# Chebyshev neighbour sums as one-pass products of exact counts and split rows, and a new order in the front block

## The chip, the cores and the metric

The kernel runs on one core of one Trainium2 chip. The metric is device microseconds of one execution, taken as the median of several runs.

## The reference, cut to what matters

Four graph layers run one after the other over 1024 nodes with 512 features and 17408 edges: a graph convolution, an equivariant tensor product, a Chebyshev layer of two convolutions and two relational layers. The change touches the Chebyshev layer:

```
deg  = segment_sum(1, src);  dinv = where(deg > 0, rsqrt(max(deg, 1)), 0)
norm = -dinv[src] * dinv[dst]
prop(h) = segment_sum(h[src] * norm, dst)
conv(x) = x @ W0 + prop(x) @ W1 + b
```

The kernel computes `prop(x) @ W1` as minus `dinv` times (counts transposed times (`dinv` times (`x @ W1`))), where `counts[s, d]` is the number of edges from node s to node d, a matrix of 1024 x 1024 that it builds itself. The first convolution is followed by a layer norm with gamma and beta and a leaky relu, the second by a residual and a layer norm with relu.

## The kernel before

The kernel is written block after block. At the end of a block all engines meet, so what is last in it (a DMA that SyncE waits for, too) holds all of them. Nodes are tiled into 8 tiles of 128 (`BINS`), features into 4 (`KT`). Nothing is planned at run time: each engine runs its list of instructions in the written order, and semaphores tie them together.

**Front block.** The edges (136 columns of 128, 17 groups of 8) get a place by destination and are scattered to HBM as slots: GpSimd issues the 136 scatters (L367), 8 to a group, and after group `ROOT_AT` takes the power -0.5 for the first layer norm (L372). TensorE runs the edge network on the groups, two to a round, and between its steps it takes the slot codes that VectorE has made (`route`, 5 codes at a time, 20 to a round, L641). VectorE makes the codes of a group in `codes(g)`, at most 12 codes ahead of TensorE; after `codes(5)` it waits for `rooted` (the power), makes `shift` (L479) and goes on with `codes(6)`, whose first code is number 48. Then come the counts: in two halves of 512 columns, TensorE multiplies one-hot tiles (L722). VectorE makes the source one-hots in a ring of 4 sets of 4 tiles (L525) and, where `by_dve(g)` says so, the destination one-hots of 8 tiles (L513); ScalarE makes the other destination one-hots and some source ones. The last act of SyncE in this block is to read 8 words of each of 19456 slots back (`v.meta`, 32 bytes each), and it waits for them (L325, L326).

**Tensor product block.** Its SyncE queue ends with the loads of the four Chebyshev weights (L1067).

**Chebyshev block** (`cheb_block`). For each of two convolutions:

- TensorE projects 8 tiles, 4 matmuls each, into banks `t % 4` (L1447). ScalarE scales each with `dinv` into `h` (L1426), and TensorE may take the bank of tile t - 4 after that (`scaled`).
- When all 8 are scaled, for each tile t: 4 matmuls with W0 (L1457), 8 matmuls of 128 x 128 counts with 128 x 512 rows `h` (L1459), and the transposes of tile t - 1 (L799). VectorE turns each tile's sums into rows and their norm (L1403 to L1419), with the power on GpSimd (L778), ScalarE copies the transposes out.
- VectorE starts the block with `list_pairs`, 39 steps, three of them large (L1370, L1372, L1373), that order the pairs of tiles for the relational layers, in the room of `basis`. GpSimd copies the listed slots' words between its powers of the first convolution. SyncE waits for the list, then loads `basis` and `loop_w` for the relational layer.

All matmuls on float32 tiles appear in the trace as two records each. Matmuls on `fp32r` tiles (L967, L968: the sums of the first layer, made of exact counts and of rows split into a rounded high part and the rest) appear as one record each.

Of the kernel before, what the change touches and what calls it, by code (L numbers as in the profile page):

```python
# [57 lines left out]
def build_program(nc, a, out):  # L58
# [9 lines left out]
    with ExitStack() as ctx:  # L68
# [7 lines left out]
        x = sb("x_rows", [P, BINS, D])  # L76
        h = sb("h_rows", [P, BINS, D])
        hT = sb("h_cols", [P, KT, N])
        by_src = sb("counts_by_src", [P, BINS, N])
        by_dst = sb("counts_by_dst", [P, BINS, N])  # L80
# [37 lines left out]
        v.by_src = by_src  # L118
        v.by_dst = by_dst
# [15 lines left out]
        v.up = sb("w_up", [P, 2, P])  # L135
        v.w4 = sb("w_mlp4", [P, D])
        v.wo = sb("w_out", [P, 2, 2, P])
        v.tp_weights = sem("tp_weights")
        v.weights_in = weights_in
# [8 lines left out]

        v.basis = sb("basis", [P, z.BASES, KT, D])
# [6 lines left out]
        v.list_hot = sb("list_hot", [P, TILES, 2])  # L156
        v.loop_w = sb("loop_w", [P, KT, D])
# [21 lines left out]
def front_block(nc, a, v):  # L179
# [21 lines left out]
    ROOT_AT = 1  # L201
    NORM_AT = 4
    with nc.cleanup_on_exit(), ExitStack() as c:
# [62 lines left out]
        def payload_parts(j, n):  # L266
# [13 lines left out]
        src_set, src_set_act, dst_set_dve, dst_set_act, hot_used, half_summed, kept_dve, kept_act, meta_in = (  # L280
            sem(n) for n in ("src_set", "src_set_act", "dst_set_dve", "dst_set_act", "hot_used", "half_summed", "kept_dve", "kept_act", "meta_in"))

        def by_dve(g):
            return g == 0 or g % 3 == 1
# [12 lines left out]
        def _(sp):  # L297
# [26 lines left out]
            with nc.allow_non_contiguous_dma(reason="slot meta"):  # L324
                sp.dma_start(v.meta[:], v.slots[0:TILES * P, 0:8].rearrange("(t p) r -> p t r", p=P)).then_inc(meta_in, 16)  # L325
            sp.wait_ge(meta_in, 16)  # L326
# [48 lines left out]
        def _(dve):  # L375
# [169 lines left out]
        def _(act):  # L545
# [56 lines left out]
            def src_hots(t):  # L602
# [3 lines left out]
                away = far[t // 6 % 2].rearrange("p t n -> p (t n)")[:, 0:HALF]  # L606
# [383 lines left out]
def tensor_product_block(nc, a, v):  # L990
# [7 lines left out]
    with nc.cleanup_on_exit(), ExitStack() as c:  # L998
# [49 lines left out]
        def _(sp):  # L1048
# [226 lines left out]
def cheb_block(nc, a, v):  # L1275
# [6 lines left out]
    x, h, hT, ps, by_src = v.x, v.h, v.hT, v.ps, v.by_src  # L1282
    r = v.by_dst[:, :, 0:D]
    with nc.cleanup_on_exit(), ExitStack() as c:  # L1284
# [3 lines left out]
        list_no = c.enter_context(nc.sbuf_tensor("list_no", [P, v.PAIRS], F32))  # L1288
# [5 lines left out]
        spare = room[:, v.PAIRS * v.PAIRS:]  # L1294
# [3 lines left out]
        low_i = c.enter_context(nc.sbuf_tensor("low_i", [P, BINS], I32))  # L1298
        list_step, list_no_set, table_set, parked = (nc.alloc_semaphore(name=f"cheb_{n}") for n in ("list_step", "list_no_set", "table_set", "parked"))
# [6 lines left out]
        def _(sp):  # L1306
# [15 lines left out]
        @blk.gpsimd  # L1322
        def _(pool):
            pool.iota(list_no[:], pattern=[[1, v.PAIRS]], base=0, channel_multiplier=0,
                      allow_small_or_imprecise_dtypes=True).then_inc(list_no_set, 1)
            pool.wait_ge(list_step, LIST_STEPS)
# [429 lines left out]
```

## Time and profile before

| what | value |
|---|---|
| time, median of 3 runs | 1544.18 us (1543.93 to 1545.69) |
| profiled execution, its own time | 1544.6 us |
| its span | 1542.9 us |
| TensorE matmul busy | 1432.1 us, 93% |
| VectorE busy | 1014.6 us, 66% |
| ScalarE busy | 588.5 us, 38% |
| GpSimd busy | 838.0 us, 54% |
| mean granted TensorE clock | 0.976 |

Times in the rows are microseconds from the start of the span. In the profile PE is TensorE, PEld its weight loads, DVE VectorE, ACT ScalarE, POOL GpSimd and SP SyncE; a q behind a name is the sequencer. The front block runs to 242, the first layer to about 330, the tensor product to 732, the Chebyshev block to 978, the relational layers to the end. The share of busy time says little here: the block structure makes it a question of which engine is last in each block, and of what TensorE does without a pause.

### The profile page before, as it was taken

What the parts mean: (1) busy time and instruction counts of PE and PEld (TensorE: products, weight loads), DVE (VectorE), ACT (ScalarE), POOL (GpSimd) and SP (SyncE); (2) the same over time, 40 slices, a digit from 0 to 9 for tenths busy, and PEclk for the clock granted to TensorE, in tenths of its full rate; (3) what the DMA queues carried; (4) which work ended last, traced back from release to release, by engine and by line L of the source; (5) the groups of instructions that cost most, each with busy time, mean ns of one, the idle gap of its engine ahead of it and who ended that gap; (6) DMA issues with size and microseconds to landing.
All of it is one profiled execution on the core that took longest, in us unless ns stands there. A gap on an engine that the chain in (4) does not pass through costs nothing. (4 is left out here: it accounts for less than half of the span.)

```text
span 1542.9 us, 19652 instructions
## 1 busy us (share of the span) xinstructions
PE 1432.1 (93%) x5458; PEld 778.4 (50%) x5458; DVE 1014.6 (66%) x1982; ACT 588.5 (38%) x1475; POOL 838.0 (54%) x1001
## 2 busy tenths in 40 slices
PE   5987697979999999997999899899999989999997
PEld 3873234656666666666444344344344444444443
DVE  8868995539888888885844122389843438995344
ACT  2457683347777777773100101453100025320000
POOL 3777761237777777761044000255777725477774
PEclk9999998989999999999999999999999989999999
DMA  7000014034444444452810000048987732697786
GB/s 272 22 27 27 27 31 30 15 107 123 123 124 124 124 124 124 124 142 76 323 66 0 0 21 28 7 164 284 346 303 210 209 86 109 219 344 241 210 264 178
DMA packets 141179, 207.55 MB, mean 135 GB/s; under 512 B 72768, under 2 KB 74304, under 8 KB 141120
## 3 DMA queue, kind: packets, MB, share of 16 engines
q0 software_dynamic: 40352, 123.02, 26.8%
q1 hardware_dynamic: 100448, 83.73, 17.2%
q8 instruction: 31, 0.51, 0.1%
q14 instruction: 28, 0.23, 0.0%
q10 hardware_dynamic: 320, 0.07, 0.0%
HBM read 147.83 MB, written 58.93 MB: 134 GB/s over the span
## 5 line engine op out<-in xcount | busy, mean ns | idle before, releaser
L1622 DVE SCALAR_TENSOR_TENSOR counts_by_dst<-ps,comp,counts_by_dst 128x512 f32<-128x512 f32 x336 | 222.3, 744 | 32.4 <-ACT counts_by_src L1668 30.8
L1709 PE MATMUL ps<-basis,h_cols 128*128 128x512 f32 x512 | 223.8, 600 | 1.5 <-PEq L1284 1.5
L1183 ACT ACTIVATE hot_y<-hot,slot 128x128 f32<-128x128 f32 x600 | 182.5, 387 | 0.1
L1080 POOL DMA_INDIRECT h_cols<-up_table,nodes x150 | 145.4, 969 | 43.4 <-issue 21.9
L1245 PEld LDWEIGHTS ps<-hot_y,msg 128*128 128x128 f32 x1200 | 157.6, 197 | 21.2 <-issue 1.4
L778 POOL TENSOR_TENSOR rstd<-rstd,minus_half 128x1 f32<-128x1 f32 x32 | 17.4, 542 | 274.9 <-DVE rstd L769 274.9
L1709 PEld LDWEIGHTS ps<-basis,h_cols 128*128 128x128 f32 x512 | 98.5, 193 | 125.0 <-issue 121.7
L1245 PE MATMUL ps<-hot_y,msg 128*128 128x128 f32 x1200 | 160.1, 277 | 0.0
L1131 DVE TENSOR_TENSOR counts_by_dst<-counts_by_dst,ps 128x1024 f32 x76 | 92.8, 1221 | 49.2 <-PE ps L1247 49.0
L1247 PE MATMUL ps<-hot_y,msg 128*128 128x384 f32 x300 | 122.3, 489 | 0.0
L1577 POOL DMA_INDIRECT counts_by_src<-rel_table,list_rows x96 | 91.2, 950 | 55.3 <-DMA rel_table<-counts_by_dst 27.3
L1088 POOL TENSOR_TENSOR vector_y<-h_cols,slot 128x768 f32<-128x768 f32 x75 | 110.9, 1479 | 3.6 <-DMA h_cols<-up_table,nodes 2.1
L1459 PE MATMUL ps<-h_rows,counts_by_src 128*128 128x512 f32 x256 | 112.5, 592 | 0.0
L1659 ACT ACTIVATE counts_by_dst<-ps,comp 128x512 f32<-128x512 f32 x128 | 75.8, 703 | 91.3 <-PE ps L1709 69.7
L1572 POOL TENSOR_TENSOR counts_by_dst<-counts_by_dst,counts_by_src 128x512 f32<-128x512 f32 x48 | 59.7, 1272 | 84.1 <-ACT counts_by_src L1668 84.1
L367 POOL DMA_INDIRECT edge_slots<-payload_rest,pos_i x80 | 83.3, 1042 | 24.4 <-issue 24.4
L525 DVE TENSOR_SCALAR hot_room<-node_no,src_f 128x512 bf16<-128x512 f16 x279 | 88.2, 392 | 6.1 <-PE ps L722 6.1
L367 POOL DMA_INDIRECT edge_slots<-counts_by_dst,pos_i x56 | 65.0, 1161 | 38.2 <-DVE payload_rest L449 21.6
L1230 PE MATMUL ps<-w_mlp,hidT 64*128 64x512 f32 x300 | 85.2, 646 | 0.2 <-ACT hidT L1161 0.2
L1577 POOL DMA_INDIRECT weights<-rel_table,list_rows x76 | 72.4, 952 | 23.1 <-issue 19.8
L1629 DVE TENSOR_SCALAR hot<-iota,list_hot 128x128 f32<-128x128 f32 x120 | 43.6, 373 | 60.8 <-PE ps L1735 60.8
L1459 PEld LDWEIGHTS ps<-h_rows,counts_by_src 128*128 128x128 f32 x256 | 48.6, 190 | 61.2 <-issue 61.2
(307 smaller groups left out, 2566.2 us busy)
## 6 DMA issues: line engine op xcount, KB each, us to landing
rel_table<-counts_by_dst SPq DMA_DIRECT2D x16, 1024.0 KB, 6.1
rel_table<-counts_by_dst SPq DMA_DIRECT2D x8, 1280.0 KB, 6.5
rel_table<-counts_by_src SPq DMA_DIRECT2D x4, 2048.0 KB
basis<-in_L_gnn_basis SPq DMA_DIRECT2D x8, 1024.0 KB, 11.3
rel_table<-counts_by_dst SPq DMA_DIRECT2D x8, 768.0 KB, 3.5
edge_slots<-zeros SPq DMA_DIRECT2D x10, 512.0 KB, 4.7
hidden<-edge_slots SPq DMA_DIRECT2D x76, 64.0 KB
weights<-in_L_gnn_W SPq DMA_DIRECT2D x4, 1024.0 KB, 10.4
```

The source lines that it names most:

```text
L367: pool.indirect_dma_start(out=v.slots, out_offset=bass.IndirectOffsetOnAxis(ap=pos_i[:, j:j + 1], axis=0), in_=payload_parts(j, 1)[0][1].r ...
L525: dve.tensor_scalar(src_hot[at % HOT_RING][:, k, :], node_no[:, half * HALF:(half + 1) * HALF], src_f[:, t:t + 1], None, ALU.is_equal).the ...
L1080: pool.indirect_dma_start(out=G[:, r, q, :], out_offset=None, in_=v.up_table, in_offset=bass.IndirectOffsetOnAxis(ap=nodes[r][:, q:q + 1], ...
L1088: pool.tensor_tensor(vector_y[r % 2][:], G[:, r, :, P:4 * P].rearrange("p q (m n) -> p q m n", n=P), slot[r][:, :, 5:8].unsqueeze(3).to_br ...
L1131: dve.tensor_tensor(dst, dst, acc_banks(b).rearrange("p a n -> p (a n)").unsqueeze(1), ALU.add).then_inc(added, 1)
L1183: last = act.activation(hot_y[b][:, q, m, :], hot[r][:, q, :], ACT.Copy, scale=slot[r][:, q, 4 + m:5 + m])
L1245: pe.matmul(A[:, k * P:(k + 1) * P], m[:, k, :], hy[:, 0, :], start=first and k == 0, stop=lastq, skip_group_check=True)
L1247: last = pe.matmul(B[:, P:4 * P], m[:, 5, :], hy[:, 1:4, :], start=False, stop=lastq, skip_group_check=True)
L1459: last = pe.matmul(ps[:, g + 1, :], by_src[:, m, t * P:(t + 1) * P], h[:, m, :], start=(m == 0), stop=(m == BINS - 1))
L1577: pool.indirect_dma_start(out=gathered(pair, q), out_offset=None, in_=table, in_offset=bass.IndirectOffsetOnAxis(ap=v.list_rows[:, 2 * pai ...
L1622: dve.scalar_tensor_tensor(row, ps[:, 4 * (t % 2) + b, :], comp[:, layer, k:k + 1], row, ALU.mult, ALU.add).then_inc(dve_mix, 1)
L1709: last = pe.matmul(ps[:, 4 * (t % 2) + b, :], hT[:, k, t * P:(t + 1) * P], basis[:, b, k, :], start=(k == 0), stop=(k == KT - 1))
```

## The change

In the Chebyshev block the tiles get second names of type `fp32r` in the same room (`twin`). ScalarE rounds each tile of counts (`rounded`), VectorE takes the difference (`rest`, bf16) and its row sum, and ScalarE writes the rounded counts over the old ones (`counts`). Rows whose rest isn't zero are marked; there are at most 4 (`FEW`). A column order of the marked rows is made with a triangle matmul, and `pick` matrices gather their rests (`few_counts`) and their rows (`few_high`, `few_low`). The scaled projections are split into `high` (ScalarE, rounded) and `low_rows` (VectorE, the rest). A tile's sum is then 8 x 2 products of `fp32r` and 2 products of 4 rows, instead of 8 float32 ones.

The list of pairs is cut in two. `list_order` runs in the first convolution's projections, behind the fourth tile; the three large steps and `list_words` run at the head of the second convolution, between the `low_part`s. So the load of `basis` and GpSimd's copies (now 3 lists to a tile in the second convolution) come later. SyncE writes the first contents of half of `rel_table` from `weights`, and loads `loop_w` behind the parked rows.

In the front block, `ROOT_AT` goes from 1 to 2, `by_dve` picks groups 0, 1, 5, 9, 13 and 17 (6) instead of 0, 1, 4, 7, 10, 13 and 16 (7), VectorE waits for the ring of sets once in two sets, for one set more, and the read of `meta` and its wait leave the block: the read is issued at the end of the tensor product, ahead of the weights.

```
-    ROOT_AT = 1
+    ROOT_AT = 2
...
         def by_dve(g):
-            return g == 0 or g % 3 == 1
+            return g < 2 or g % 4 == 1
...
-                sp.dma_start(v.meta[:], v.slots[0:TILES * P, 0:8].rearrange("(t p) r -> p t r", p=P)).then_inc(meta_in, 16)
-            sp.wait_ge(meta_in, 16)
...
-                if at >= HOT_RING:
-                    dve.wait_ge(hot_used, at - HOT_RING + 1)
+                if at >= HOT_RING and at % 2 == 0:
+                    dve.wait_ge(hot_used, at - HOT_RING + 2)
...
-                away = far[t // 6 % 2].rearrange("p t n -> p (t n)")[:, 0:HALF]
+                away = far[(made + t // 6) % 2].rearrange("p t n -> p (t n)")[:, 0:HALF]
...
             for r in range(TAIL, RING):
                 sp.wait_ge(slot_in[r], 32 * (LAST + 1))
+            with nc.allow_non_contiguous_dma(reason="slot meta"):
+                sp.dma_start(v.meta[:], v.slots[0:v.TILES * P, 0:8].rearrange("(t p) r -> p t r", p=P)).then_inc(v.meta_in, 16)
             for n, name in enumerate(("L2_gnn_W1_0", "L2_gnn_W1_1", "L2_gnn_W2_0", "L2_gnn_W2_1")):
                 sp.dma_start(v.weights[:, n], a[name].rearrange("(k p) n -> p k n", p=P)).then_inc(v.weights_in[n], 16)
...
+        high = v.h_exact
+        low_rows = [v.loop_exact[:, t, :] for t in range(KT)] + [v.by_dst_exact[:, t, D:2 * D] for t in range(KT, BINS)]
+        counts = v.by_src_exact
+        rest = v.basis[:].rearrange("p b k n -> p (b k n)")[:, 0:BINS * N // 2].bitcast(BF16).rearrange("p (m n) -> p m n", n=N)
+        rounded = v.basis_exact[:].rearrange("p b k n -> p (b k n)")[:, BINS * N // 2:BINS * N // 2 + 2 * N].rearrange("p (b n) -> p b n", n=N)
...
+            for n in range(2):
+                sp.wait_ge(v.weights_in[n], 32 if n == 0 else 16)
             for t in range(BINS // 2, BINS):
-                sp.dma_start(table_rows[t], by_src[:, :, 0:D]).then_inc(table_set, 16)
+                sp.dma_start(table_rows[t], v.weights[:, 0:2].rearrange("p b k n -> p (b k) n")).then_inc(table_set, 16)
             sp.wait_ge(list_step, LIST_STEPS)
             load_relational(sp, a, v, 0)
-            load_loop(sp, a, v, 0)
             sp.wait_ge(table_set, 16 * BINS // 2)
             for t in range(BINS):
                 sp.wait_ge(row_step, 2 * (BINS + t + 1))
                 sp.dma_start(v.x_parked[t * P:(t + 1) * P, :], x[:, t, :]).then_inc(parked, 16)
+            load_loop(sp, a, v, 0)
             sp.wait_ge(parked, 16 * BINS)
...
-            tile_roots_pool(pool, v, 2 * BINS, norm_step, rooted, copy_list, v.PAIRS // LIST_SET)
+            lists = v.PAIRS // LIST_SET
+            per = -(-lists // BINS)
+            for u in range(2 * BINS):
+                t = u % BINS
+                pool.wait_ge(norm_step, 3 * u + 3)
+                pool.tensor_tensor(v.rstd[:, t:t + 1], v.rstd[:, t:t + 1], v.minus_half[:, 0:1], ALU.pow).then_inc(rooted, 1)
+                if u == BINS:
+                    pool.wait_ge(list_step, LIST_STEPS)
+                    pool.wait_ge(v.meta_in, 16)
+                if u >= BINS:
+                    for k in range(t * per, min(lists, (t + 1) * per)):
+                        copy_list(k)
 
...
+            def low_part(conv, t):
+                dve.wait_ge(high_set, conv * BINS + t + 1)
+                dve.scalar_tensor_tensor(low_rows[t], ps[:, t % 4, :], v.dinv_cheb[:, t:t + 1], high[:, t, :].bitcast(F32),
+                                         ALU.mult, ALU.subtract).then_inc(scaled, 1)
+
+            for m in range(BINS):
+                dve.wait_ge(rounded_set, m + 1)
+                dve.scalar_tensor_tensor(rest[:, m, :], by_src[:, m, :], 1.0, rounded[:, m % 2, :].bitcast(F32), ALU.mult, ALU.subtract,
+                                         accum_out=rest_sum[:, m:m + 1]).then_inc(rest_set, 1)
+                low_part(0, m)
+                if m == 3:
+                    list_order()
+            dve.wait_ge(rest_set, BINS)
+            dve.tensor_scalar(marked, rest_sum, 0.0, None, ALU.not_equal).then_inc(few_step, 1)
+            dve.wait_ge(few_step, 1)
+            dve.tensor_reduce(marked_total, marked, AX.X, ALU.add).then_inc(few_total, 1)
+            dve.wait_ge(few_made, 3)
+            dve.tensor_tensor_scan(seen_few, ones_few, marked, 0.0, ALU.mult, ALU.add).then_inc(few_step, 1)
+            dve.wait_ge(before_ready, 1)
+            dve.tensor_copy(before_few, ps[:, 4, 0:1]).then_inc(few_step, 1)
+            dve.wait_ge(few_step, 3)
+            dve.scalar_tensor_tensor(rank_few, seen_few, before_few[:, 0:1], marked, ALU.add, ALU.mult).then_inc(few_step, 1)
+            dve.wait_ge(few_step, 4)
+            for out_ in (pick, pick_b):
+                dve.tensor_tensor(out_[:], rank_few.unsqueeze(2).to_broadcast([P, BINS, FEW]),
+                                  v.iota1[:, 0:FEW].unsqueeze(1).to_broadcast([P, BINS, FEW]), ALU.is_equal).then_inc(picked, 1)
             dve.wait_ge(affine_in, 64)
             for t in range(BINS):
...
+                if conv == 1:
+                    dve.wait_ge(few_kept, 2)
+                    list_places()
+                    low_part(1, 0)
+                    low_part(1, 1)
+                    list_codes()
+                    low_part(1, 2)
+                    low_part(1, 3)
+                    list_sums()
+                    low_part(1, 4)
+                    list_words()
+                    for t in range(5, BINS):
+                        low_part(1, t)
...
+                    if conv == 0:
+                        act.activation(rounded[:, t % 2, :], by_src[:, t, :], ACT.Copy).then_inc(rounded_set, 1)
                     act.wait_ge(projected, conv * BINS + t + 1)
-                    act.activation(h[:, t, :], ps[:, t % 4, :], ACT.Copy, scale=v.dinv_cheb[:, t:t + 1]).then_inc(scaled, 1)
+                    act.activation(high[:, t, :], ps[:, t % 4, :], ACT.Copy, scale=v.dinv_cheb[:, t:t + 1]).then_inc(high_set, 1)
+                    if conv == 0:
+                        act.wait_ge(rest_set, t + 1)
+                        act.wait_ge(rounded_set, t + 1)
+                        act.activation(counts[:, t, :], rounded[:, t % 2, :].bitcast(F32), ACT.Copy).then_inc(exact_set, 1)
+                if conv == 0:
+                    for n in range(2):
+                        act.wait_ge(few_summed, n + 1)
+                        act.activation(few_counts[:, n * D:(n + 1) * D], ps[0:FEW, 6 + n, :], ACT.Copy).then_inc(few_kept, 1)
+                for n, few in enumerate((few_high, few_low)):
+                    act.wait_ge(rows_few, 2 * conv + n + 1)
+                    act.activation(few, ps[0:FEW, 4 + n, :], ACT.Copy).then_inc(rows_few_kept, 1)
                 for t in range(BINS + 1):
...
+                if conv == 0:
+                    pe.wait_ge(few_total, 1)
+                    pe.wait_ge(few_made, 3)
+                    pe.matmul(ps[:, 4, 0:1], before_m, marked_total, start=True, stop=True).then_inc(before_ready, 1)
+                    pe.wait_ge(picked, 2)
+                    for n in range(2):
+                        for m in range(BINS):
+                            last = pe.matmul(ps[0:FEW, 6 + n, :], pick_b[:, m, :], rest[:, m, n * D:(n + 1) * D], start=(m == 0), stop=(m == BINS - 1))
+                        last.then_inc(few_summed, 1)
+                else:
+                    pe.wait_ge(kept, BINS)
                 pe.wait_ge(scaled, base + BINS)
+                for n in range(2):
+                    for m in range(BINS):
+                        last = pe.matmul(ps[0:FEW, 4 + n, :], pick[:, m, :], high[:, m, :] if n == 0 else low_rows[m], start=(m == 0), stop=(m == BINS - 1))
+                    last.then_inc(rows_few, 1)
+                pe.wait_ge(exact_set, BINS)
...
-                            last = pe.matmul(ps[:, g + 1, :], by_src[:, m, t * P:(t + 1) * P], h[:, m, :], start=(m == 0), stop=(m == BINS - 1))
+                            pe.matmul(ps[:, g + 1, :], counts[:, m, t * P:(t + 1) * P], high[:, m, :], start=(m == 0), stop=False)
+                            pe.matmul(ps[:, g + 1, :], counts[:, m, t * P:(t + 1) * P], low_rows[m], start=False, stop=False)
+                        if t == 0:
+                            pe.wait_ge(few_kept, 2)
+                            pe.wait_ge(rows_few_kept, 2 * conv + 2)
+                        pe.matmul(ps[:, g + 1, :], few_counts[:, t * P:(t + 1) * P], few_high, start=False, stop=False)
+                        last = pe.matmul(ps[:, g + 1, :], few_counts[:, t * P:(t + 1) * P], few_low, start=False, stop=True)
                         last.then_inc(summed, 1)
```

Left out of it are the declarations of rooms and semaphores, and `list_order`, whose steps are the first 19 of `list_pairs` unchanged. `list_places`, `list_codes`, `list_sums` are its three large steps (L1370, L1372, L1373), `list_words` the rest.

## Rows read from the trace of the kernel before

**Rows 1.** PE matmuls of the first layer, in order of time: start us, busy us.

```profile
285.99 0.39 PE L967 MATMUL ps<-rows_high,adj 128*128 128x512 f32 x1
...
293.04 0.39 PE L968 MATMUL ps<-rows_low,adj 128*128 128x512 f32 x1
```

**Rows 2.** Its weight loads, all engines in order of time.

```profile
285.99 0.19 PEld L968 LDWEIGHTS ps<-rows_low,adj 128*128 128x128 f32 x1
```

**Rows 3.** PE in the Chebyshev block, in order of time.

```profile
732.06 30.44 PE L1447 MATMUL ps<-weights,h_cols 128*128 128x512 f32 x64 [2.15 <-PEq L998]
763.38 3.67 PE L1457 MATMUL ps<-weights,h_cols 128*128 128x512 f32 x8 [0.87 <-ACT h_rows L1426]
766.88 7.03 PE L1459 MATMUL ps<-h_rows,counts_by_src 128*128 128x512 f32 x16
773.75 3.60 PE L1457 MATMUL ps<-weights,h_cols 128*128 128x512 f32 x8
...
848.49 0.60 PE L799 MATMUL ps<-ident,counts_by_dst 128*128 128x128 f32 x4
854.83 1.09 PE L799 MATMUL ps<-ident,counts_by_dst 128*128 128x128 f32 x4 [5.74 <-DVE counts_by_dst L1419]
855.71 30.00 PE L1447 MATMUL ps<-weights,h_cols 128*128 128x512 f32 x64
886.58 3.67 PE L1457 MATMUL ps<-weights,h_cols 128*128 128x512 f32 x8 [0.87 <-ACT h_rows L1426]
```

**Rows 4.** DVE at the head of the Chebyshev block, in order of time.

```profile
732.27 0.20 DVE L1350 CAST basis<-tile_bin 128x76 f32<-128x76 int32 x1 [4.42 <-POOL list_no L1324]
...
739.29 6.18 DVE L1370 TENSOR_TENSOR basis<-basis,list_no 128x5776 f32<-128x5776 f32 x1
...
757.91 0.20 DVE L1374 CAST code_i<-code_f 128x76 int32<-128x76 f32 x1
...
761.78 4.91 DVE L1393 TENSOR_TENSOR x_rows<-x_rows,counts_by_dst 128x512 f32<-128x512 f32 x8
```

**Rows 5.** Groups by form: line, engine, operation, out<-in, count | busy us, mean ns | idle before.

```profile
L1426 ACT ACTIVATE h_rows<-ps,dinv_cheb 128x512 f32<-128x512 f32 x16 | 11.0, 688 | 51.5 <-PE ps L1447 51.5
...
L867 DVE SCALAR_TENSOR_TENSOR adj<-adj,diagonal 128x1024 fp32r<-128x1024 f32 x8 | 9.8, 1224 | 0.3
...
L903 ACT ACTIVATE counts_by_src<-ps 128x1024 f32<-128x1024 f32 x8 | 8.1, 1022 | 11.8 <-PE ps L949 11.8
...
L513 DVE TENSOR_TENSOR counts_by_src<-place_no,dst_h 128x1024 bf16<-128x1024 f16 x6 | 7.3, 1212 | 0.0
...
L1403 DVE SCALAR_TENSOR_TENSOR counts_by_dst<-ps,ndinv_cheb,counts_by_dst 128x512 f32<-128x512 f32 x8 | 6.0, 751 | 40.0 <-PE ps L1459 40.0
```

**Rows 6.** One stretch: length, busy of each engine (x instructions), PEclk, DMA share, GB/s.

```profile
189.00:192.00 3.00, 3.00 (x8) 0.84 (x6) 1.56 (x3) 0.00 (x0) 2.39 (x3) 0.50 0.11 37
```

**Rows 7.** POOL in the front block, in order of time.

```profile
51.91 0.97 POOL L367 DMA_INDIRECT edge_slots<-counts_by_dst,pos_i  x1 [0.31 <-issue]
57.12 2.82 POOL L372 TENSOR_TENSOR rstd<-rstd,minus_half 128x8 f32<-128x8 f32 x1 [4.24 <-DVE rstd L736]
```

**Rows 8.** DVE in the front block, in order of time.

```profile
60.33 0.17 DVE L479 SCALAR_TENSOR_TENSOR shift<-moments,rstd 128x8 f32<-128x8 f32 x1
...
135.32 5.10 DVE L525 TENSOR_SCALAR hot_room<-node_no,src_f 128x512 bf16<-128x512 f16 x16 [2.35 <-PE ps L722]
...
231.63 2.48 DVE L542 COPY counts_by_dst<-ps 128x512 f32<-128x512 f32 x4 [1.70 <-PE ps L725]
```

**Rows 9.** PE in the front block, codes 48 and 49.

```profile
62.56 0.68 PE L641 MATMUL ps<-hot_room 128*128 128x152 f32 x4
```

**Rows 10.** PE between the halves and at the end of the front block.

```profile
188.82 3.59 PE L701 MATMUL ps<-zero_b 128*128 128x512 bf16 x8 [3.43 <-DVE counts_by_dst L536]
...
242.14 3.65 PE L949 MATMUL ps<-ident,counts_by_dst 128*128 128x128 f32 x16 [10.54 <-PEq L203]
```

**Rows 11.** Waits of the SP queue: total us, times, longest.

```profile
SPq L203 <- DMA slot_meta<-edge_slots: 12.6, 1, 12.6
```

More of the change, by code:

```diff
@@ L76, in build_program, with twin @@
         x = sb("x_rows", [P, BINS, D])
+        def twin(name, shape):
+            with nc.sbuf_tensor(name, shape, F32R) as room:
+                return room
+        h_exact = twin("h_exact", [P, BINS, D])
         h = sb("h_rows", [P, BINS, D])
         hT = sb("h_cols", [P, KT, N])
+        by_src_exact = twin("by_src_exact", [P, BINS, N])
         by_src = sb("counts_by_src", [P, BINS, N])
+        by_dst_exact = twin("by_dst_exact", [P, BINS, N])
         by_dst = sb("counts_by_dst", [P, BINS, N])
@@ L1282, in cheb_block @@
     x, h, hT, ps, by_src = v.x, v.h, v.hT, v.ps, v.by_src
+    FEW = 4
+    assert (z.E // (1 << 12)) <= FEW
     r = v.by_dst[:, :, 0:D]
@@ L1293, in cheb_block @@
         ranked = room[:, 0:v.PAIRS * v.PAIRS].rearrange("p (j k) -> p j k", k=v.PAIRS)
-        spare = room[:, v.PAIRS * v.PAIRS:]
+        spare = room[:, BINS * N // 2 + 2 * N:]
+        assert v.PAIRS * v.PAIRS <= BINS * N // 2 + 2 * N
         ones_pairs, low, low_seen, high_rank, pair_code, pair_rank = (spare[:, n * v.PAIRS:(n + 1) * v.PAIRS] for n in range(6))
@@ L1298, in cheb_block, with tmp @@
         low_i = c.enter_context(nc.sbuf_tensor("low_i", [P, BINS], I32))
+        high = v.h_exact
[3 more added lines that the diff above has]
+        rounded = v.basis_exact[:].rearrange("p b k n -> p (b k n)")[:, BINS * N // 2:BINS * N // 2 + 2 * N].rearrange("p (b n) -> p b n", n=N)
+        def tmp(name, shape, dt=F32):
+            return c.enter_context(nc.sbuf_tensor("few_" + name, shape, dt))
+        before_m = v.up[:, 0, :]
+        rest_sum, marked, seen_few, rank_few, ones_few = (v.up[:, 1, n * BINS:(n + 1) * BINS] for n in range(5))
+        marked_total, before_few = (v.up[:, 1, 5 * BINS + n:5 * BINS + n + 1] for n in range(2))
+        list_no = v.up[:, 1, 6 * BINS:6 * BINS + v.PAIRS]
+        pick = tmp("pick", [P, BINS, FEW], F32R)
+        pick_b = tmp("pick_b", [P, BINS, FEW], BF16)
+        few_counts = tmp("counts", [FEW, N], F32R)
+        few_high = v.w4_exact[0:FEW, :]
+        few_low = v.wo_exact[0:FEW].rearrange("p a q n -> p (a q n)")
+        (rounded_set, rest_set, exact_set, high_set, few_step, few_made, few_total, before_ready, picked, few_summed, few_kept, rows_few, rows_few_kept) = (
+            nc.alloc_semaphore(name=f"cheb_{n}") for n in (
+                "rounded_set", "rest_set", "exact_set", "high_set", "few_step", "few_made", "few_total", "before_ready", "picked", "few_summed",
+                "few_kept", "rows_few", "rows_few_kept"))
         list_step, list_no_set, table_set, parked = (nc.alloc_semaphore(name=f"cheb_{n}") for n in ("list_step", "list_no_set", "table_set", "parked"))
@@ L1323, in _ @@
         def _(pool):
-            pool.iota(list_no[:], pattern=[[1, v.PAIRS]], base=0, channel_multiplier=0,
+            pool.iota(list_no, pattern=[[1, v.PAIRS]], base=0, channel_multiplier=0,
                       allow_small_or_imprecise_dtypes=True).then_inc(list_no_set, 1)
-            pool.wait_ge(list_step, LIST_STEPS)
+            pool.memset(ones_few, 1.0).then_inc(few_made, 1)
+            pool.memset(before_m, 1.0).then_inc(few_made, 1)
+            pool.wait_ge(few_made, 2)
+            pool.affine_select(out=before_m, in_=before_m, compare_op=ALU.is_gt, fill=0.0, base=0,
+                               pattern=[[1, P]], channel_multiplier=-1).then_inc(few_made, 1)
             first = [pool.alloc_register(f"list_first{k}") for k in range(LIST_SET)]
@@ L1346, in step, with list_order @@
                 dve.wait_ge(list_step, steps[0])
-            def list_pairs():
+            def list_order():
                 dve.wait_ge(list_no_set, 1)
                 step(dve.tensor_copy(low[:], v.tile_bin[:, 1:v.PAIRS + 1]))
-                step(dve.scalar_tensor_tensor(pair_code, list_no[:], float(BINS), low, ALU.mult, ALU.add))
+                step(dve.scalar_tensor_tensor(pair_code, list_no, float(BINS), low, ALU.mult, ALU.add))
                 step(dve.tensor_copy(low_i[:], v.group_total[:].rearrange("p (b h) -> p b h", h=2)[:, :, 0]))
@@ L1369, in list_pairs, with list_places, list_codes, list_sums @@
                 step(dve.tensor_tensor(pair_rank, high_rank, low_seen, ALU.add))
+            def list_places():
                 step(dve.tensor_tensor(ranked, pair_rank.unsqueeze(1).to_broadcast([P, v.PAIRS, v.PAIRS]),
[L1371 removed]
+                                       list_no.unsqueeze(2).to_broadcast([P, v.PAIRS, v.PAIRS]), ALU.is_equal))
+            def list_codes():
                 step(dve.tensor_tensor(ranked, ranked, pair_code.unsqueeze(1).to_broadcast([P, v.PAIRS, v.PAIRS]), ALU.mult))
+            def list_sums():
                 step(dve.tensor_reduce(code_f[:, 0:v.PAIRS], ranked, AX.X, ALU.add))
+            def list_words():
                 step(dve.tensor_copy(code_i[:], code_f[:, 0:v.PAIRS]))
```

20 lines of the change are left out of this document (11 added, 9 removed).

## The prediction

> **What bounds the kernel.** I read the page first: TensorE matmuls fill 93% of the span, so the question is where TensorE waits and what its work costs per product. Then the order of TensorE's instructions in the Chebyshev block. Its neighbour sums are 8 float32 products a tile: from 766.88 to 773.75, so 0.859 us a product and 6.87 a tile; four products with W0 take 3.43 and the transposes 0.44. That is 10.74 us a tile, 85.1 us from 763.38 to 848.49, without a pause [rows 3]. Each convolution starts with 8 projections, 30 us, in which VectorE and ScalarE have little to do but in the first the list. TensorE is the bound of both loops. At the end of the front block nothing computes from 234.1 (231.63 + 2.48) to 242.14: TensorE stands 10.54 us, and SyncE is in its wait for the read of `meta`, 12.6 us [rows 8, 10, 11].
>
> **The products.** What `fp32r` costs with exact counts and split rows is shown in the first layer: from 285.99 to 293.04 there are 31 starts, 0.227 us each [rows 1]. A tile of the new sum is 16 + 2 = 18 of them, 4.09 us instead of 6.87. The two products of 4 rows have 512 columns too, and I take the same pace. The tile falls from 10.74 to 7.96, and a convolution's loop by 8 x 2.78 = 22.3 us. VectorE's chain for a tile of the first convolution is about 6.3 us (848.49, where the last sums end, to 854.83, where its rows are transposed) [rows 3]; TensorE leaves it 7.5 between the sums of two tiles, so TensorE stays the bound. GpSimd's copies are hidden behind the second loop.
>
> The weight load of each product is 0.19 us long and starts with the matmul before it [rows 1, 2]. Here a rule of the Trainium skill speaks against the change ("TensorE: Matmul & The Clock Gate", section on packing small matmuls): weight loads overlap running matmuls only where the row group differs, and here each uses all rows. By it each one-pass product would pay its load in full; that is a rival below. The trace disagrees for this very form, since a start every 0.227 us leaves no room for 0.19 of load.
>
> **Head of the first convolution.** Here the change adds a chain. The prices: ScalarE 1.02 us for 128 x 1024 (L903, about 0.95 when one follows another), 0.69 for a scaled tile (L1426); VectorE 1.22 for `rest` (L867) and 0.75 for `low_part` (L1403) [rows 5]. The first four tiles go at TensorE's pace of 3.43; `high` of tile 3 starts near 748.8 (732.06 + 4 x 3.43 + 2.9 for the cold start), `low_part` ends near 750.3. Then comes `list_order`, 7.0 us (732.27 to 739.29) [rows 4], up to 757.3. Behind it, each tile is a ring between two engines: rounded 1.0, `rest` 1.25, `counts` 0.95, so 3.3 us with waits. `rest` of tile 4 ends at 758.6, of tile 7 at 768.5, `low_part` 7 at 769.2. Eight small steps (about 0.2 each) and one small float32 matmul with its wait follow: `pick` is ready near 771.3. TensorE had ended its projections at 762.5, so it stands 8.9 us. Then 16 bf16 products (0.216 each at full clock by my estimate, just under the 0.227) and 16 of `fp32r` (3.63).
>
> The clock comes on top. After 3.43 us without a matmul, 8 bf16 products took 3.59 us, 0.45 each, with a granted clock of 0.50, the 1.2 GHz level [rows 6, 10]. The 64 records of the two projections took 30.4 and 30.0 instead of 27.5 (32 x 0.859), so a cold start costs 2.5 to 2.9 [rows 3]. I add 2.9. So the loop starts at 771.4 + 3.5 + 2.9 + 3.6 = 781.4 instead of 763.4: 18.0 us later. The bias adds (4.91 [rows 4]) behind `pick` end long before the first sum. First convolution: -22.3 + 18.0 = **-4.3 us**. If the products of 4 columns do not bring the clock back, the 32 run at 0.45: 4 to 5 us more. If the list steps overlap better, 3 us less.
>
> **Head of the second convolution.** Counted from 854.7, when VectorE is free: three steps of 6.2, `list_words` 3.85 (757.91 to 761.78) [rows 4] and eight `low_part`s of 0.75 are 28.5 us, and `low_part` 0 and 1 wait for projections that start cold (1.4 and 2.6 us). With small gaps the last ends at 32.9; TensorE's projections end at 31.0 and its loop before started at 886.58, which is 31.9 [rows 3]. The banks come free in time (projection 7 needs `low_part` 3, at 19.7). 16 products more are 3.6: the loop starts at 36.6, 4.7 later. TensorE's pause of 1.9 lies between 0.87, which cost next to nothing (3.67 for the next 8 records instead of 3.60), and the 3.43 that halved the clock; I take no loss and keep 2.5 for the range. Second convolution: -22.3 + 4.7 = **-17.6 us**. The load of `basis` now goes out about 30 us into this convolution, with 60 us of sums to hide 4 MB and two small loads; the table's first contents go out at the same time as before. The slot read takes 12.6 in SyncE's wait [rows 11] and now stands ahead of the weights, 42 us before they are needed. I cost these at nothing; without that cover the read would cost its 12.6.
>
> **The front block.** The read leaves: the last copies end at 234.1, and if I allow 1.1 for the meeting of the engines TensorE starts at 235.2, not 242.14: **-6.9**.
>
> `ROOT_AT` = 2 moves the power behind the third group of scatters. GpSimd's last scatter of group 1 starts at 51.91, the next could start at 53.2. Eight, each 0.97 and a gap of 0.30 and now and then longer, take to 63.8, the power 2.82 [rows 7]: 66.6. VectorE, which went on at 60.33, stands until then, 6.3 us, with `codes(6)` behind it [rows 8]. TensorE took codes 48 and 49 at 62.56 with no pause before them [rows 9]; they would be ready at 68.4. So what is late next is TensorE, by 5.9 us, and everything in its order with it; VectorE is ahead of TensorE in this stage, not behind it, so this is not made good. A pause of that length halves the clock: another 2.3. Together **+8.2**. The scatters end 4 us earlier, which helps nobody once the read is gone.
>
> The rest is small. One group of destination one-hots fewer on VectorE, 1.13 (1.21 in a row of its like, with overlap [rows 5]). The coarser wait lets VectorE start again one set of 1.0 us later at 135.32 [rows 8], where it is the bound, and likewise in the second half. Together **+0.9**; from 0 to 2.
>
> **Sum.** -4.3 - 17.6 - 6.9 + 8.2 + 0.9 = -19.7 us. Against the profiled execution's own 1544.6 (span 1542.9) that is 1524.9; it lies 0.4 above the median of 1544.18, so I say **1524.5 us**. The part's own range is 1519 to 1530. Differences below 0.2%, 3 us, can't be told from none.
>
> **Rivals.**
>
> 1. The power costs nothing (0.16). If scatters run faster while VectorE stands, or TensorE has slack behind code 48, the 8.2 fall away: 1516. Against it: TensorE has no idle time before 62.56 and few pauses after.
> 2. The 4-column products keep the clock at half, or the second pause does too (0.16). 5 to 7 us more: 1531. No row shows a product of this shape.
> 3. Weight loads aren't hidden (0.02). 320 products of `fp32r` at 0.19 more and 16 of bf16 at 0.1 are 62 us: 1587, slower than before. It decides from 0.06 us extra for each product (19.7 / 320). Rows 1 and 2 speak against it.
> 4. The ring at the first head is much worse, or a DMA moved late (weights, `basis`) holds a block: 15 us and more, so no change or somewhat slower: 1540 to 1550 (0.06). It needs the head of the first convolution at twice its 18 us.
> 5. My forecast, both losses and both gains as sized: 0.60.
>
> **Numbers.** The range 1513 to 1533 takes in cases 1, 2 and 5 with the bounds of their terms, and leaves 0.15 outside with what is beyond them. Faster by over 0.2%: 0.93; within: 0.03; slower: 0.04.
>
> **What would show it.** Of the changed kernel: sums of a tile about 4.1 us and tiles of 7.96 in both loops; a pause of TensorE of about 9 us ahead of the `pick` products, with low clock behind it; the second loop 36 to 37 us after the last rows of the first; TensorE at work 1 us after the last copies of the front block; and in it a pause of about 6 us near 63, with GpSimd's power near 64 to 67. The forecast is wrong if the pace of the 18 products is not 0.227, if TensorE doesn't stand near 63, or if the loops turn out bound by VectorE.

## The result and the profile after

The changed kernel takes **1523.6 us** (median of 4 runs, 1522.5 to 1526.26) against 1544.06 (4 runs, 1542.47 to 1545.69): ratio 0.9868, 95% interval 0.9855 to 0.9882. Forecast were 1524.5 us and a range of 1513 to 1533. The profiled execution took 1526.26 us with a span of 1524.5, so it lies 2.7 above its median; on spans the change is 18.4 us (1542.9 to 1524.5), on medians 20.5. The number was right. Several of its terms were not, and their errors nearly cancelled.

The span falls into three parts, cut where TensorE starts the first layer, the Chebyshev block and the relational block. These are TensorE's instructions in order of time in the changed kernel (start us, busy us), to be held against [rows 3, 10]:

```profile
241.28 3.45 PE L958 MATMUL ps<-ident,counts_by_dst 128*128 128x128 f32 x16 [3.55 <-PEq L215]
...
731.04 30.38 PE L1557 MATMUL ps<-weights,h_cols 128*128 128x512 f32 x64 [2.16 <-PEq L1007]
768.30 0.56 PE L1563 MATMUL ps<-w_up 128*128 128x1 f32 x2 [6.88 <-issue]
769.70 5.71 PE L1567 MATMUL ps<-basis,few_pick_b 128*4 128x512 bf16 x16 [0.84 <-DVE few_pick_b L1473]
775.34 2.02 PE L1574 MATMUL ps<-h_exact,few_pick 128*4 128x512 f32 x8
779.04 3.60 PE L1583 MATMUL ps<-weights,h_cols 128*128 128x512 f32 x8
...
851.32 1.09 PE L808 MATMUL ps<-ident,counts_by_dst 128*128 128x128 f32 x4 [5.58 <-DVE counts_by_dst L1516]
...
883.33 2.01 PE L1574 MATMUL ps<-h_exact,few_pick 128*4 128x512 f32 x8 [1.66 <-DVE by_dst_exact L1451]
...
887.00 3.60 PE L1583 MATMUL ps<-weights,h_cols 128*128 128x512 f32 x8
...
957.56 1.09 PE L808 MATMUL ps<-ident,counts_by_dst 128*128 128x128 f32 x4 [3.87 <-ACT counts_by_dst L801]
960.20 2.04 PE L1841 MATMUL ps<-basis,h_cols 128*128 128x512 f32 x2 [1.54 <-PEq L1297]
```

The kernel before starts its relational block here:

```profile
978.66 31.74 PE L1709 MATMUL ps<-basis,h_cols 128*128 128x512 f32 x68 [1.47 <-PEq L1284]
```

The front block gives 0.86 us (241.28 against 242.14) where a loss of 2.2 was forecast. The Chebyshev block is 229.16 us long (731.04 to 960.20) and was 246.60 (732.06 to 978.66): -17.4 where -21.9 was forecast. From the relational block to the end, by the profiled executions' own times, both take 566 us (1526.26 - 960.20 and 1544.6 - 978.66). So the front was 3.1 better than forecast and the block 4.5 worse.

The head of the first convolution is easy to see: TensorE stands 6.88 us, then 0.84 more, and the first loop starts 48.0 us after the block (779.04 - 731.04) instead of 31.3. These are stretches of 2 us of the changed kernel: length, busy of PE, PEld, DVE, ACT, POOL, then the granted clock, DMA share and GB/s.

```profile
762.00:764.00 2.00, 0.00 (x0) 0.00 (x0) 1.28 (x3) 1.27 (x3) 0.00 (x0) 0.93 0.00 0
764.00:766.00 2.00, 0.00 (x0) 0.00 (x0) 0.62 (x1) 2.00 (x3) 0.00 (x0) 0.50 0.00 0
...
772.00:774.00 2.00, 2.00 (x6) 0.58 (x5) 2.00 (x5) 0.59 (x1) 0.00 (x0) 0.51 0.00 0
774.00:776.00 2.00, 2.00 (x10) 0.64 (x9) 0.46 (x1) 0.55 (x1) 0.00 (x0) 1.00 0.00 0
```

The clock falls to its 1.2 GHz level in the pause and is back at 1.00 from 774, while the products of 4 columns still run (they end near 779). The 16 bf16 products take 5.71 us; at full clock, in a kernel below, they take 3.62.

A tile is 8.36 us long in the loops, not 7.96. This is the end of one, matmuls first:

```profile
803.74 3.60 PE L1583 MATMUL ps<-weights,h_cols 128*128 128x512 f32 x8
...
810.41 0.40 PE L1585 MATMUL ps<-h_exact,by_src_exact 128*128 128x512 f32 x1
810.65 0.40 PE L1586 MATMUL ps<-by_dst_exact,by_src_exact 128*128 128x512 f32 x1
810.98 0.49 PE L1590 MATMUL ps<-w_exact,few_counts 4*128 4x512 f32 x1
811.31 0.39 PE L1591 MATMUL ps<-wo_exact,few_counts 4*128 4x512 f32 x1
811.64 0.66 PE L808 MATMUL ps<-ident,counts_by_dst 128*128 128x128 f32 x4
812.13 1.45 PE L1583 MATMUL ps<-weights,h_cols 128*128 128x512 f32 x3
```

and its weight loads:

```profile
810.19 0.19 PEld L1585 LDWEIGHTS ps<-h_exact,by_src_exact 128*128 128x128 f32 x1
810.42 0.19 PEld L1586 LDWEIGHTS ps<-by_dst_exact,by_src_exact 128*128 128x128 f32 x1
810.98 0.18 PEld L1590 LDWEIGHTS ps<-w_exact,few_counts 4*128 4x128 f32 x1 [0.37 <-issue]
811.08 0.19 PEld L1591 LDWEIGHTS ps<-wo_exact,few_counts 4*128 4x128 f32 x1
811.63 0.42 PEld L808 LDWEIGHTS ps<-ident,counts_by_dst 128*128 128x128 f32 x4 [0.37 <-issue]
```

Among the products of 128 rows a start follows every 0.23 us, and each load begins with the product before it. The load of the first 4-row product doesn't: it begins at 810.98, with its own product, after 0.37 us without a load. The load for the transposes, which goes back to 128 rows, does the same. The load of the second 4-row product starts 0.10 us after the product before it (811.08 against 810.98). From 810.65 there are three steps of 0.33.

### The profile page after: what moved, and what is told of

It is laid out like the page before. It is cut to its first block and busy times, and to the rows that moved or that the text cites. A ratio compares the mean times of both kernels' runs of the same rounds, so it can differ in the third digit from the quotient of the medians.

```text
span 1524.5 us, 19896 instructions
## 1 busy us (share of the span) xinstructions
PE 1406.5 (92%) x5533; PEld 787.4 (52%) x5540; DVE 1037.5 (68%) x2020; ACT 610.4 (40%) x1506; POOL 829.7 (54%) x1004
## 3 DMA queue, kind: packets, MB, share of 16 engines
q1 hardware_dynamic: 100448, 83.73, 17.4%
## 5 line engine op out<-in xcount | busy, mean ns | idle before, releaser
L1382 POOL TENSOR_TENSOR rstd<-rstd,minus_half 128x1 f32<-128x1 f32 x16 | 8.6, 540 | 190.3 <-DVE rstd L778 190.3
L1709 POOL DMA_INDIRECT weights<-rel_table,list_rows x76 | 72.2, 951 | 23.1 <-issue 18.9
L1709 POOL DMA_INDIRECT counts_by_dst<-rel_table,list_rows x64 | 60.9, 951 | 25.6 <-issue 17.4
L731 PE MATMUL ps<-hot_room,counts_by_src 128*128 128x512 bf16 x252 | 62.0, 380 | 11.3 <-DVE hot_room L534 8.9
```

What stands on the lines that cost most here:

```text
L1709: pool.indirect_dma_start(out=gathered(pair, q), out_offset=None, in_=table, in_offset=bass.IndirectOffsetOnAxis(ap=v.list_rows[:, 2 * pai ...
```

## The experiments

Eight kernels were run. The power's place in both kernels, the slot read moved, and the list behind the picks ran beside the kernel before at 1543.81 us (median of 17 runs); both front edits, the Chebyshev part alone, both repairs and the rows of zeros ran beside it at 1543.25 (15 runs).

Starts of a stage are read from one profiled execution of each kernel, and those scatter too. Three of the kernels below have the same front block (`ROOT_AT` 1 in the changed kernel), and their first layer starts at 235.81, 234.88 and 234.42. So 1.4 us there can't be told from none.

### The power's place, in the changed kernel

```
-    ROOT_AT = 2
+    ROOT_AT = 1
```

> The changed kernel with ROOT_AT = 1 again. Theory (VectorE stands 6.8 us for the power, TensorE 6.3 us at code 48, plus a cold clock of 2.3 us): 8 us faster than the changed kernel, near 1515.5 us, and no pause of TensorE at code 48. Rival (the pause is made good later, or the earlier end of the scatters carries the block): within 2 us of the changed kernel, 1522 to 1525 us.

Measured: **1517.67 us** (1516.94 to 1518.19), ratio 0.9836 (0.982 to 0.9851), 5.9 below the changed kernel. TensorE in order of time around code 48, first in the changed kernel:

```profile
68.58 1.38 PE L650 MATMUL ps<-hot_room 128*128 128x152 f32 x4 [6.33 <-DVE hot_room L478]
69.75 3.62 PE L681 MATMUL ps<-h_rows,w 128*128 128x512 f32 x4
...
74.99 1.04 PE L686 MATMUL ps<-ident,h_rows 128*128 128x128 f32 x8
```

and then with `ROOT_AT` at 1:

```profile
62.27 0.68 PE L650 MATMUL ps<-hot_room 128*128 128x152 f32 x4
62.79 1.88 PE L681 MATMUL ps<-h_rows,w 128*128 128x512 f32 x4
...
65.80 1.04 PE L686 MATMUL ps<-ident,h_rows 128*128 128x128 f32 x8
```

The pause of 6.33 us is there (5.9 forecast), and at 74.99 against 65.80 TensorE is 9.19 late (8.2 forecast): 6.31 by the pause and 2.88 by the clock, seen in the four products of 128 x 512 that take 3.62 instead of 1.88. But at the first layer the difference is only 5.47 (241.28 against 235.81). So 3.7 us were made good on the way, which the prediction had ruled out. The two kernels' destination one-hots of the second half, on VectorE, show where most of it was. The changed kernel:

```profile
202.71 33.18 DVE L534 TENSOR_SCALAR hot_room<-node_no,src_f 128x512 bf16<-128x512 f16 x113 [3.46 <-PE ps L731]
```

With `ROOT_AT` at 1:

```profile
195.52 35.09 DVE L534 TENSOR_SCALAR hot_room<-node_no,src_f 128x512 bf16<-128x512 f16 x113 [4.07 <-PE ps L731]
```

The same 113 instructions take 1.9 us less. That recurs in the other kernels' traces: 33.2 to 33.3 us for the 113 in all four with the power at 2, 35.0 to 35.3 in the three with it at 1 whose row holds 113. GpSimd's last scatter starts at 221.70 in the changed kernel:

```profile
221.70 0.97 POOL L376 DMA_INDIRECT edge_slots<-payload_rest,pos_i  x1 [0.30 <-issue]
```

and at 225.35 in the other:

```profile
225.35 0.97 POOL L376 DMA_INDIRECT edge_slots<-payload_rest,pos_i  x1 [0.30 <-issue]
```

While scatters run, VectorE does 23 one-hots in 7 us, 0.30 each; in the 4 us from 226 on, with none (in the other kernel the last ends at 226.3), 16, which is 0.25 each, in both kernels. These are stretches of the changed kernel: length, busy of VectorE (x instructions), granted clock, DMA share, GB/s.

```profile
204.00:211.00 7.00, 7.00 (x23) 1.00 0.10 32
226.00:230.00 4.00, 4.00 (x16) 1.00 0.00 0
```

A rival is that the scatters' traffic slows VectorE, and not GpSimd at work on them. The next kernel's trace speaks against it: there the read of the slots is under way, with 54 GB/s instead of some 32 and no scatter, and VectorE keeps the faster pace.

```profile
230.00:234.00 4.00, 4.00 (x17) 1.00 1.87 54
```

Earlier scatters leave VectorE 9 us more at the faster pace (221.7 + 1 to 236 against 226.3 to 230.6). That the faster pace comes from the scatters' absence is read from these traces; no run changed the scatters alone. Of the other 1.8 us, 1.4 lie at the start of the one-hot stage: there 8 products take 2.92 us with `ROOT_AT` at 1, where the granted clock falls to half, against 7 in 1.67 in the changed kernel.

### The power's place, in the kernel before

```
-    ROOT_AT = 1
+    ROOT_AT = 2
```

> The kernel before with ROOT_AT = 2 alone. Theory: TensorE loses 8 us near 63 as in the changed kernel, but the scatters end 4 us earlier, so the read of the slots ends near 237; the block ends when the last copies do, near 242, so the time moves by only 0 to +1.5 us (1544 to 1546 us) and the wait at the block's end turns from the read to the copies. Rival (the pause isn't there without the rest of the new order): 4 us faster, since the scatters and so the read end earlier.

Measured: 1543.18 us (1540.79 to 1547.68, 12 runs), ratio 1.0003 (0.9992 to 1.0014): **no difference**. The pause at code 48 is there, 5.06 us. Yet TensorE starts the first layer at

```profile
240.76 1.94 PE L949 MATMUL ps<-ident,counts_by_dst 128*128 128x128 f32 x16 [3.57 <-PEq L203]
```

no later than before (242.14; the 1.4 us between them are within the scatter of starts). Its pause is 3.57 instead of 10.54: the scatters ended 4.1 us earlier (last start 221.62, before 225.73), the read of `meta` began earlier, and its wait of 12.5 us was over when the last copies ended.

### The slot read moved, in the kernel before

```
-            with nc.allow_non_contiguous_dma(reason="slot meta"):
-                sp.dma_start(v.meta[:], v.slots[0:TILES * P, 0:8].rearrange("(t p) r -> p t r", p=P)).then_inc(meta_in, 16)
-            sp.wait_ge(meta_in, 16)
...
+            with nc.allow_non_contiguous_dma(reason="slot meta"):
+                sp.dma_start(v.meta[:], v.slots[0:v.TILES * P, 0:8].rearrange("(t p) r -> p t r", p=P)).then_inc(v.meta_in, 16)
             for n, name in enumerate(("L2_gnn_W1_0",
...
+            pool.wait_ge(v.meta_in, 16)
```

> The kernel before with the read of the slots moved out of the front block and nothing else. Theory: 6.9 us faster, near 1537 us; TensorE starts 1 us after the last copies. Rival (the read delays the weights or the last gathers where it now stands): 0 to 4 us faster.

Measured: **1536.47 us** (1535.94 to 1538.79, 6 runs), 7.3 below the median beside it, while the ratio over the pairs says less, 0.9963 (0.9948 to 0.9977). In the trace the gain is the forecast one, 242.14 - 235.17 = 6.97 us:

```profile
235.17 3.65 PE L947 MATMUL ps<-ident,counts_by_dst 128*128 128x128 f32 x16 [3.77 <-PEq L204]
```

### Both front edits, in the kernel before

The two edits above together.

> The kernel before with both front edits together: the slot read moved behind the front block and ROOT_AT at 2. Alone, the first moved the first layer's start from 242.14 to 235.17, and the second to 240.76, because GpSimd's scatters ended 4.5 us earlier and the read with them. Theory: the two savings are one and the same wait, so together the start is set by the pause at code 48 and lies near 240.7; the median is 1540 to 1543, later than with the read moved alone (1536.5). Rival: the two are independent and add, start near 233.8 and median near 1536.

Measured: 1542.58 us (1537.91 to 1547.58, 11 runs), ratio 0.9999 (0.9988 to 1.0011).

```profile
241.59 1.94 PE L947 MATMUL ps<-ident,counts_by_dst 128*128 128x128 f32 x16 [3.56 <-PEq L204]
```

That closes a square. The first layer starts at 242.14 with neither edit, 240.76 with the later power alone, 235.17 with the moved read alone, 241.59 with both. Either edit alone takes the read out of the critical path; with the read gone the later power is pure loss: 6.4 us at the first layer, 6.1 by the medians (1542.58 against 1536.47). **The two savings are one wait**, and the rival that they add (233.8) is out.

The two profiled executions lie only 1.8 us apart (1538.34 and 1536.52), and the reason is worth knowing. Both kernels run the same code from the first layer to the Chebyshev block, behind a pause of 3.56 and 3.77 us. These are the first 5 us behind it, busy of TensorE only, first with the read moved alone and then with both edits:

```profile
235.00:240.00 5.00, 4.83 (x18) 0.50 0.42 109
242.00:247.00 5.00, 5.00 (x24) 1.00 0.50 136
```

The first layer takes 87.8 us in the one and 84.8 in the other, the tensor product 402.2 and 400.6. So a pause of this length cost the clock in one execution and not in the other, and a single trace can hide 4.6 of 6.4 us in stages that no edit touched. It is not the 0.2 us between the pauses: with both repairs and with the rows of zeros (below) it is 3.55 us each time, and the granted clock of the next 5 us is 0.50 and 1.00. Here the medians have to speak.

### The Chebyshev part alone

The changed kernel with the front block of before: `ROOT_AT` 1, the old order of one-hots and ring wait, and the slot read with its wait inside the front block.

> The Chebyshev part of the change alone: the new products, few rows and two-part pair list with the front block of before (ROOT_AT 1, the old order of destination one-hots and ring waits, and the slot read inside the front block with its wait). Theory: the first layer starts at 242.1 and the block at 732.1 as before, the block is 17.4 us shorter, as in the changed kernel, and the median is about 1526.5. Then the new front order as a whole is worth only about 1 us in the first layer's start (241.28 against 242.14) and at most 3 in the median. Rival: the front order is worth nothing or costs, and this kernel is as fast as the changed one or faster, 1523 or less.

Measured: **1525.48 us** (1523.7 to 1527.13, 4 runs), ratio 0.9881 (0.9866 to 0.9896), 17.8 below the kernel before beside it; the block's own length had changed by 17.4. The first layer starts at 241.93:

```profile
241.93 3.43 PE L961 MATMUL ps<-ident,counts_by_dst 128*128 128x128 f32 x15 [10.21 <-PEq L215]
```

So most of the gain is the Chebyshev block's, and the new front order as a whole is worth about 2 us by the medians; the two kernels' runs overlap (1525.48 against 1523.6), so that it gives anything is not shown.

### The list behind the picks

```
                 low_part(0, m)
-                if m == 3:
-                    list_order()
...
+            list_order()
             dve.wait_ge(affine_in, 64)
```

> The changed kernel with list_order moved from behind the fourth tile to behind the two pick steps. Theory (the list pushes the ring between ScalarE and VectorE past TensorE's projections, and with it pick): pick is ready 5 us earlier, the cold clock stays or gets shorter, 5 to 8 us faster than the changed kernel, 1516 to 1519 us. Rival (the ring itself is the slower one, or the bias adds and the list then delay the first sums): 0 to 2 us.

Measured: **1519.74 us** (1519.15 to 1526.78), ratio 0.9863 (0.9841 to 0.9884). In the changed kernel `list_order` (7 us on VectorE) stood in the ring ahead of the picks. TensorE in order of time with it behind them:

```profile
762.94 0.35 PE L1562 MATMUL ps<-w_up 128*128 128x1 f32 x2 [1.89 <-issue]
764.14 4.91 PE L1566 MATMUL ps<-basis,few_pick_b 128*4 128x512 bf16 x16 [0.84 <-DVE few_pick_b L1471]
...
772.67 0.59 PE L1582 MATMUL ps<-weights,h_cols 128*128 128x512 f32 x1
```

The pause falls from 6.88 to 1.89 us, and the loop starts 42.0 us after the block (730.66) instead of 48.0: 6.0 us, within the forecast. The median fell by 3.9 only; beside `ROOT_AT` 1 the same edit was worth 5.8 (1517.67 to 1511.91, the next run). Two short pauses (1.89 and 0.84) still brought some low clock: the same view gives 0.50 from 764 to 766 and 0.80 from 766 to 768.

### Both repairs

`ROOT_AT` 1 and the late `list_order`.

> The changed kernel with ROOT_AT back at 1 and with list_order moved behind the two picks. Apart, the first moved the start of the Chebyshev block 6.1 us earlier and the second moved the first loop 6.0 us earlier from there. My theory: they lie in different stages and add, so the first layer starts near 235.8, the block near 724.9, its first loop 42.0 us after it, and the median is about 1512 us. Rival: TensorE's clock or a wait between the stages takes part of it back, as the medians of the two runs alone (1517.7 and 1519.7, so 5.9 and 3.9 below the changed kernel) may hint: 1514 to 1517.

Measured: **1511.91 us** (1510.22 to 1513.83), ratio 0.9798 (0.9784 to 0.9811). First layer 234.88, block 724.80, first loop 764.88, 40.1 us after it. The low clock of the run before isn't in this one: its 16 bf16 products take 3.62 us. Neither repair takes from the other: the two together are 11.7 us below the changed kernel, the two alone 5.9 and 3.9 by their medians. The pair gives 1.9 us more than its parts, as much as the missing low clock gives in the traces (40.1 us to the loop instead of 42.0).

### Rows of zeros under the few marked rows

The kernel beside it with stationaries of 128 rows for the last two products of a tile:

```
-        few_counts = tmp("counts", [FEW, N], F32R)
-        few_high = v.w4_exact[0:FEW, :]
-        few_low = v.wo_exact[0:FEW].rearrange("p a q n -> p (a q n)")
+        few_counts = tmp("counts", [P, N], F32R)
+        few_high = v.w4_exact[:]
+        few_low = v.wo_exact[:].rearrange("p a q n -> p (a q n)")
...
+            for few_t in (few_counts[:], few_high, few_low):
+                pool.memset(few_t.bitcast(F32), 0.0).then_inc(few_made, 1)
```

> The same as the kernel with ROOT_AT 1 and the late list_order, but the few marked rows stand in stationaries of 128 rows (few_counts, few_high and few_low have 128 partitions, all but the first four zero), so that the last two products of a tile have the shape of the sixteen before them. In the changed kernel each of the last three steps of a tile (to the first 4-row product, to the second, to the transposes) took 0.33 us where a product took 0.23. Theory: a weight load of 4 rows, or the change of size beside it, isn't hidden, and with 128 rows the tile falls from 8.36 to about 8.05 us, the two loops give 5 us, and the median lies about 5 us below the kernel beside it. Rival: the extra time belongs to the accumulation's end or to the operand's place and not to the rows; the tile stays at 8.36 and the median where it is. The computed result is the same.

Measured: **1505.33 us** (1500.55 to 1508.5), ratio 0.9758 (0.9744 to 0.9771), the fastest of all and 38 us below the kernel before. The end of a tile:

```profile
806.58 0.40 PE L1587 MATMUL ps<-by_dst_exact,by_src_exact 128*128 128x512 f32 x1
806.81 0.39 PE L1591 MATMUL ps<-w_exact,few_counts 128*128 128x512 f32 x1
807.04 0.39 PE L1592 MATMUL ps<-wo_exact,few_counts 128*128 128x512 f32 x1
807.27 0.60 PE L808 MATMUL ps<-ident,counts_by_dst 128*128 128x128 f32 x4
807.71 3.60 PE L1584 MATMUL ps<-weights,h_cols 128*128 128x512 f32 x8
```

and its weight loads:

```profile
806.58 0.19 PEld L1591 LDWEIGHTS ps<-w_exact,few_counts 128*128 128x128 f32 x1
806.82 0.19 PEld L1592 LDWEIGHTS ps<-wo_exact,few_counts 128*128 128x128 f32 x1
807.04 0.59 PEld L808 LDWEIGHTS ps<-ident,counts_by_dst 128*128 128x128 f32 x4
```

The loads begin with the product before, the three steps of 0.33 are 0.23, and the tile is 8.02 us. With 32 times the rows the products got cheaper: it is the 4-row stationaries that cost, 0.10 us at each of three steps, into them, from one to the other and back to 128 rows. The middle step doesn't change the row count, so the change of it is not the whole cause; what makes the middle one longer is not shown. From one loop start to the block's next projections the first loop shrank from 73.2 to 70.5 us, and the whole block from 220.74 to 215.42: 5.3 of the 6.6 us between the medians. The rest lies within the scatter of the two kernels' runs. The profiled executions differ by 9.7, but 4.85 of that are there before the block starts (724.80 against 719.95), in code that is the same.

## Why the prediction was right, and where it was not

In the profiled execution the sum was -19.7 and the measurement -18.3 (1544.6 to 1526.26). By its own steps:

- **Pace of a product.** Forecast 0.227, measured 0.231 among products of 128 rows. The rival that weight loads aren't hidden is out for these: 0.19 us of load fits beside each. By the Trainium skill ("TensorE: Matmul & The Clock Gate", section on packing small matmuls) a load is hidden only where the row group differs. The trace disagrees: loads of the same 128 rows are hidden between starts 0.23 us apart, and those where the row count changes are not started early (0.37 us without a load before them).
- **The tile.** This is the mis-sized term. "The two products of 4 rows have 512 columns too, and I take the same pace" was wrong: 8.36 instead of 7.96. Three steps of 0.33 instead of 0.23 are 0.30, the transposes' 0.49 instead of 0.44 and the slower pace 0.05 each. The two loops, start to next stage, gave 19.2 and 18.9 us (91.45 to 72.28 and 92.08 to 73.20) instead of 22.3 each: 6.5 us missed. The zero rows show that the 4-row shape is the cause of the 0.30.
- **First head.** Forecast +18.0, measured +16.7. The mechanism is as told: a ring between two engines behind the list, the pause, the half clock (some 2.1 us on the bf16 products, 2.9 forecast), and its return during the 4-column products, so the rival that these keep it low is out. Moving the list gave back 6.0.
- **Second head.** Forecast +4.7, measured +3.9 (35.7 us from the last rows to the loop, before 31.8). No clock was lost after its pause of 1.66 us.
- **Read.** Forecast -6.9, measured -6.97 by itself.
- **Power.** Forecast +8.2, measured +5.47 at the first layer and 5.9 in the median; in the kernel before with the read moved it is 6.4 and 6.1. Pause and clock were there, 9.19 together; "so this is not made good" and "which helps nobody once the read is gone" are the steps that failed: the one-hots of the second half go faster once the scatters are over, and a stretch of low clock fell away. The rival that the power costs nothing is out.
- **Ring wait and one-hots.** Forecast +0.9 (0 to 2). With the read moved in both, the start is 235.17 in the kernel before and 235.81 in the changed one with `ROOT_AT` 1: +0.64, less than the 1.4 us by which starts of one front block scatter. So the term is not resolved; anything from -0.8 to +0.6 is seen.

The front's terms are -6.97 + 0.64 + 5.47 = -0.86, forecast +2.2. They are steps from one trace to the next, so that they add up is no check of them. The block's are -38.1 + 20.6 = -17.4 against -44.6 + 22.7 = -21.9. One error of 3.1 hid most of one of 4.5, so that the total came within 1 us of the forecast was in part luck.

What stays open: why two short pauses brought some low clock in one run and not in another; why the pause of 3.55 us ahead of the first layer brought it in one execution (0.50 with both repairs) and not in another (1.00 with the rows of zeros); why the step between two 4-row products is long; and how much of the 1.9 us on VectorE is the scatters' doing.

## What to carry to other kernels

Try small stationaries that stand in a row of full ones in the same shape, zeros and all: two products of 4 rows among those of 128 cost 0.3 us a tile here, and with 128 rows nothing more than their pace. Where two edits each shorten the same wait, price them together: here the second, on top of the first, gave nothing and cost 6 us. And in a head where a chain of two engines decides, order it so that what nobody awaits yet stands behind what TensorE awaits: 7 us of list work moved behind the picks gave 6.

## What the runs showed of the chip that was not expected

- The load of a 4-row stationary behind 128-row ones is not started early: 0.33 us from start to start instead of 0.23. The step between two 4-row products and the return to 128 rows are 0.33 too.
- VectorE's 128 x 512 16-bit one-hots take 0.30 us each while GpSimd issues scatters and 0.25 after them, also with 54 GB/s of other DMA traffic.
- The same pause of 3.55 us ahead of the first layer was followed by a granted clock of 0.50 in one execution and of 1.00 in another.
- GpSimd's power of 128 x 8 took 2.82 us before [rows 7] and 1.71 in the changed kernel, at a place where VectorE stood still:

```profile
65.02 1.71 POOL L381 TENSOR_TENSOR rstd<-rstd,minus_half 128x8 f32<-128x8 f32 x1
```
